# A graph network kernel: the sorted destinations in five pieces, the weights one a step, the join ahead of the input's scales, and layer 0 begun without a barrier

### What is the reference?

```python
h = relu(_ln(x))
# first network: messages along the edges, averaged at their destination
msg = relu(concat([h[src], edge_attr]) @ W_msg + b_msg)
mean = segment_sum(msg, dst) / maximum(counts, 1)[:, None]
y = concat([h, mean]) @ W_upd + b_upd
x = x + relu(_ln(y) * gamma + beta + h)
# second network: three attention layers
h0 = x
h = relu(_ln(x)) @ Wemb
for l in range(3):
    Q, K, V = h @ Wq[l] + bq[l], h @ Wk[l] + bk[l], h @ Wv[l] + bv[l]
    score = exp(clip(sum_per_head(K[src] * Q[dst]) / sqrt(16), -5, 5))
    attn = segment_sum(V[src] * score, dst) / (segment_sum(score, dst) + 1e-6)
    h = _ln(h + attn @ Wo[l] + bo[l]) * ln1_g[l] + ln1_b[l]
    h = _ln(h + relu(h @ W1[l] + b1[l]) @ W2[l] + b2[l]) * ln2_g[l] + ln2_b[l]
out = h0 + h
```

### Which lines change?

The broadcast of the sorted destinations to all partitions is made in five pieces of 2,560, and `same` is built a piece at a time at steps 8, 28, 48, 68 and 88. The seventeen loads of the layers' weights are issued one a step from step 31 on. On VectorE the join of tile v - 6 stands ahead of the scales of the input tile v - 1. The folded biases are made in the update stage, at the chunk EC - 3. Layer 0's first five loads are issued in the drain of the update stage, each waiting for its own rows; the wait for all stores is kept for the first gather alone. Buffers of the layers are laid out so that the first ones do not overlap what the drain still uses, and TensorE's first steps of layer 0 wait for the drain's use of their PSUM banks.

```diff
-        TABLES_AT = 6
+        FOLD_AT = EC - 3
         u_place = {key: r for r, key in enumerate(u_order)}
         m_begun = {u_place["slot", c] - U_LAG: c for c in range(EC)}
+        piece_at = {u_place["slot", k * EC // PIECES] - U_LAG - 2: k for k in range(PIECES)}
+        weights_at = u_place["slot", 4]
+        rows_at = U_STEPS + 7
 
         def u_tile(v):
...
-            sp.dma_start(dst_sorted[:, :], dst_line[0:EROWS].partition_broadcast(P)).then_inc(dst_line_in, 16)
+            sp.dma_start(dst_piece[:, 1:PIECE + 1], dst_line[0:PIECE].partition_broadcast(P)).then_inc(dst_line_in, 16)
...
-            for t, v in ((wq[:, :, :], Wq.rearrange("l k f -> k l f")), (wk[:, :, :], Wk.rearrange("l k f -> k l f")),
-                         (wv[:, :, :], Wv.rearrange("l k f -> k l f")), (wo[:, :, :], Wo.rearrange("l k f -> k l f")),
-                         (w1[:, :, :], W1.rearrange("l k f -> k l f"))):
-                sp.dma_start(t, v).then_inc(weights_loaded, 16)
+
+            def load_piece(v):
+                k = piece_at.get(v)
+                if k:
+                    sp.wait_ge(tables_ready, 2 + k)
+                    sp.dma_start(dst_piece[:, :], dst_line[k * PIECE - 1:(k + 1) * PIECE].partition_broadcast(P)
+                                 ).then_inc(dst_line_in, 16)
+
+            weights = [(wq[:, :, :], Wq.rearrange("l k f -> k l f")), (wk[:, :, :], Wk.rearrange("l k f -> k l f")),
+                       (wv[:, :, :], Wv.rearrange("l k f -> k l f")), (wo[:, :, :], Wo.rearrange("l k f -> k l f")),
+                       (w1[:, :, :], W1.rearrange("l k f -> k l f"))]
             for l in range(L):
-                sp.dma_start(w2[:, l, :, :], W2[l].rearrange("(c k) f -> k c f", k=P)).then_inc(weights_loaded, 16)
-                sp.dma_start(g2_rows[:, l, :], ln2_g[l].partition_broadcast(P)).then_inc(weights_loaded, 16)
-                sp.dma_start(c_rows[:, l, :], ln2_b[l].partition_broadcast(P)).then_inc(weights_loaded, 16)
-                sp.dma_start(bo_rows[:, l, :], bo[l].partition_broadcast(P)).then_inc(weights_loaded, 16)
+                weights.append((w2[:, l, :, :], W2[l].rearrange("(c k) f -> k c f", k=P)))
+                weights.append((g2_rows[:, l, :], ln2_g[l].partition_broadcast(P)))
+                weights.append((c_rows[:, l, :], ln2_b[l].partition_broadcast(P)))
+                weights.append((bo_rows[:, l, :], bo[l].partition_broadcast(P)))
+
+            def load_weight(n):
+                if 0 <= n < len(weights):
+                    t, w = weights[n]
+                    sp.dma_start(t, w).then_inc(weights_loaded, 16)
+
+            def load_rows(v):
+                t = tile_of(v)
+                if t and t[1] == "dense":
+                    r, _, l, n = t
+                    if r < 8:
+                        sp.wait_ge(u["result"], U_STEPS)
+                    else:
+                        sp.wait_ge(f["normed"], r - 7)
+                    if l:
+                        w = place_of["dense", l - 1, n]
+                        sp.wait_ge(n_stored[w % 4], stores_before(w + 1, w % 4))
+                    else:
+                        w = u_place["node", n]
+                        sp.wait_ge(h_landed[w % 4], h_stores(w + 1, w % 4))
+                    sp.dma_start(flat(n_in[r % 8]), rows_of(tabs[l], "dense", n)).then_inc(n_loaded[r % 8], 16)
 
             for v in range(U_STEPS + U_DRAIN):
                 load_x(v + AHEAD)
...
+                load_piece(v + 12)
+                load_weight(v - weights_at)
                 store_x1(v - 7)
                 store_h(v - 12)
-            for q in range(4):
-                sp.wait_ge(n_stored[q], stores_before(0, q))
-                sp.wait_ge(h_landed[q], h_stores(U_STEPS, q))
-            sp.sem_inc(u["stored"], 1)
-
-            def load_rows(v):
-                t = tile_of(v)
-                if t and t[1] == "dense":
-                    r, _, l, n = t
-                    if r >= 8:
-                        sp.wait_ge(f["normed"], r - 7)
-                    if l:
-                        w = place_of["dense", l - 1, n]
-                        sp.wait_ge(n_stored[w % 4], stores_before(w + 1, w % 4))
-                    sp.dma_start(flat(n_in[r % 8]), rows_of(tabs[l], "dense", n)).then_inc(n_loaded[r % 8], 16)
+                if rows_at <= v < rows_at + AHEAD:
+                    load_rows(v - rows_at)
 
             def load_x1(v):
                 t = tile_of(v)
@@ -578,10 +598,13 @@
                         sp.dma_start(e_rinv[h * HD:(h + 1) * HD, :], inv_tab[k, h].partition_broadcast(HD)
                                      ).then_inc(a["inv_in"], 16)
 
-            for v in range(AHEAD):
-                load_rows(v)
             for v in range(STEPS + DRAIN):
...
-            for v in range(AHEAD):
-                load_rows(v)
             for v in range(STEPS + DRAIN):
                 load_rows(v + AHEAD)
+                if v == 2:
+                    for q in range(4):
+                        sp.wait_ge(n_stored[q], stores_before(0, q))
+                        sp.wait_ge(h_landed[q], h_stores(U_STEPS, q))
+                    sp.sem_inc(u["stored"], 1)
                 load_x1(v - 5)
...
-            wait_alone(pool, u["stored"], 1, pool_passed)
...
                     if k == 0:
                         wait_alone(pool, resolved_rows, 2 * 16 * EC * R, pool_passed)
+                        wait_alone(pool, u["stored"], 1, pool_passed)
...
+            def fold_biases(v):
+                if m_begun.get(v) == FOLD_AT:
+                    pe.wait_ge(weights_loaded, 16 * (5 + 4 * L))
+                    for l in range(L):
+                        for n, (w, b) in enumerate(((wq[:, l, :], VO), (wk[:, l, :], VO), (wv[:, l, :], VO),
+                                                    (w1[:, l, 0:P], VF2), (w1[:, l, P:2 * P], VF2))):
+                            at = 2 * (5 * l + n)
+                            mm = pe.matmul(ps[:, 6, at:at + 1], w, vec_cols[:, b * L + l:b * L + l + 1], start=True,
+                                           stop=True)
+                    mm.then_inc(folds_made, 1)
+
             pe.wait_ge(centered, 3)
             for v in range(U_STEPS + U_DRAIN):
                 turn_x(v - 3)
                 turn_message(v - 3)
                 project_update(v - 4)
                 project_message(v - 4)
+                fold_biases(v - 4)
                 embed(v - 10)
                 turn_x1(v - 9)
 
-            pe.wait_ge(u["stored"], 1)
-            pe.wait_ge(weights_loaded, 16 * (5 + 4 * L))
-            for l in range(L):
-                for n, (w, v) in enumerate(((wq[:, l, :], VO), (wk[:, l, :], VO), (wv[:, l, :], VO),
-                                            (w1[:, l, 0:P], VF2), (w1[:, l, P:2 * P], VF2))):
-                    at = 2 * (5 * l + n)
-                    mm = pe.matmul(ps[:, 7, at:at + 1], w, vec_cols[:, v * L + l:v * L + l + 1], start=True, stop=True)
-            mm.then_inc(folds_made, 1)
-            pe.wait_ge(folded_ready, 1)
-
             X, Y, Z = 5, 6, 7
 
...
-            act.wait_ge(u["stored"], 1)
...
-            def make_tables():
-                dve.wait_ge(dst_line_in, 32)
-                dve.tensor_tensor(same_next[:, :, :], dst_s[:, :, :], dst_next[:, :, :],
-                                  ALU.is_equal).then_inc(tables_ready, 1)
-                dve.wait_ge(tables_ready, 1)
-                dve.scalar_tensor_tensor(last_idx[:, :, :], same_next[:, :, :], float(SKIP), dst_s[:, :, :],
-                                         ALU.mult, ALU.add).then_inc(tables_ready, 1)
-                dve.memset(same[:, 0:1], 0.0)
-                dve.tensor_tensor(same[:, 1:EROWS], dst_sorted[:, 1:EROWS], dst_sorted[:, 0:EROWS - 1],
-                                  ALU.is_equal).then_inc(tables_ready, 1)
-                dve.wait_ge(tables_ready, 3)
+            def build_same(v):
+                k = piece_at.get(v)
+                if k is None:
+                    return
+                dve.wait_ge(dst_line_in, 16 * (k + 2))
+                if k == 0:
+                    dve.tensor_tensor(same_next[:, :, :], dst_s[:, :, :], dst_next[:, :, :],
+                                      ALU.is_equal).then_inc(tables_ready, 1)
+                    dve.wait_ge(tables_ready, 1)
+                    dve.scalar_tensor_tensor(last_idx[:, :, :], same_next[:, :, :], float(SKIP), dst_s[:, :, :],
+                                             ALU.mult, ALU.add).then_inc(tables_ready, 1)
+                    dve.memset(same[:, 0:1], 0.0)
+                at = k * PIECE
+                first = 0 if k else 1
+                dve.tensor_tensor(same[:, at + first:at + PIECE], dst_piece[:, 1 + first:PIECE + 1],
+                                  dst_piece[:, first:PIECE], ALU.is_equal).then_inc(tables_ready, 1)
...
+            def fold_rows(v):
+                if m_begun.get(v) != FOLD_AT:
+                    return
```

(95 more changed lines are left out.)

### What did one profiled run look like?

The page is one execution under the profiler, slowest core; times in us unless marked ns, Lnnn a source line. Parts: engine busy times, 40 slices in busy tenths (PEclk is TensorE's granted clock), DMA queues, the critical chain, the costliest instruction groups (busy, mean ns, idle before and its releaser), DMA issues.

```text
span 3608.2 us, 63185 instructions
## 1 busy us (share of the span) xinstructions
PE 3027.6 (84%) x16511; PEld 2167.4 (60%) x16511; DVE 2934.5 (81%) x8172; ACT 2530.6 (70%) x5695; POOL 2550.1 (71%) x2282
## 2 busy tenths in 40 slices
PE   6653777877778799999999999999999999999930
PEld 1212555655556567777777777777776666676620
DVE  8975999999998668888887788888878899999930
ACT  1323777777777788888888888888887777787720
POOL 2654888888882167878885788788857777777566
PEclk9996999999999999999999999999999999999965
DMA  2005344443434333333333433333335455555432
GB/s 82 1 1 169 120 131 130 127 132 123 130 123 125 116 106 102 116 112 105 113 112 105 119 106 113 112 112 106 114 104 159 143 150 144 148 146 149 136 104 79
DMA packets 276778, 417.47 MB, mean 116 GB/s; under 512 B 93922, under 2 KB 99058, under 8 KB 276196
## 3 DMA queue, kind: packets, MB, share of 16 engines
q1 hardware_dynamic: 234852, 349.17, 31.1%
q0 software_dynamic: 41600, 64.54, 6.8%
HBM read 244.12 MB, written 170.76 MB: 115 GB/s over the span
## 4 chain that ended last, share of the span: by engine, by line
PE 28%; DVE 27%; issue 17%; POOL 11%; ACT 7%; DMA 6%; SPq 3%; DVEq 0%; POOLq 0%; ACTq 0%
PE ps L1011 9%; DVE x_bn L324 5%; POOL n_out L764 4%; PE ps L1026 3%; PE ps L1025 3%; POOL n_scaled L759 3%; DVE x_sum L1453 3%; DVE n_norm L1704 3%; PE ps L988 3%; DVE n_bn L324 2%; DMA dst_rows<-h_tab,dst_place 2%; DVE x_out L1469 2%; DVE x_sum L1463 2%; POOL src_rows L748 2%; ACT L1166 2%
## 5 line engine op out<-in xcount | busy, mean ns | idle before, releaser
L759 POOL TENSOR_TENSOR n_scaled<-n_norm,g_rows 128x512 f32<-128x512 f32 x369 | 481.0, 1303 | 342.3 <-DVE n_norm L1704 339.1
L1011 PE MATMUL ps<-n_T,w 128*128 128x512 f32 x1476 | 703.8, 599 | 10.9 <-ACT n_relu L1238 10.8
L764 POOL TENSOR_TENSOR n_out<-n_scaled,c_rows 128x512 f32<-128x512 f32 x369 | 532.5, 1443 | 102.3 <-POOL n_scaled L759 102.3
L1215 ACT ACTIVATE n_norm<-n_in,n_sh,n_rs 128x128 f32<-128x128 f32 x1476 | 603.9, 482 | 0.0
L1025 PE MATMUL ps<-w,n_relu 128*128 128x128 f32 x2952 | 570.9, 275 | 0.0
L1026 PE MATMUL ps<-w,n_relu 128*128 128x128 f32 x2952 | 570.7, 275 | 0.0
L1238 ACT ACTIVATE n_relu<-ps,folded 128x512 f32<-128x512 f32 x738 | 462.1, 678 | 96.5 <-PE ps L1011 95.5
L1704 DVE TENSOR_SCALAR n_norm<-ps,n_bn,n_rs 128x128 f32<-128x128 f32 x1476 | 504.4, 404 | 13.5
L1025 PEld LDWEIGHTS ps<-w,n_relu 128*128 128x128 f32 x2952 | 446.0, 191 | 106.5 <-issue 106.5
L1011 PEld LDWEIGHTS ps<-n_T,w 128*128 128x128 f32 x1476 | 270.8, 192 | 312.6 <-issue 311.9
L1026 PEld LDWEIGHTS ps<-w,n_relu 128*128 128x128 f32 x2952 | 448.2, 192 | 0.0
(11 more groups left out here) (188 smaller groups left out, 6934.4 us busy)
## 6 DMA issues: line engine op xcount, KB each, us to landing
n_in<-h_tab SPq DMA_DIRECT2D x294, 256.0 KB, 2.7
h_tab<-n_out SPq DMA_DIRECT2D x246, 256.0 KB, 3.2
x_tab<-x_out SPq DMA_DIRECT2D x123, 256.0 KB, 3.6
h_tab<-h_out SPq DMA_DIRECT2D x123, 256.0 KB, 3.1
n_add<-x_tab SPq DMA_DIRECT2D x123, 256.0 KB, 3.1
x_in<-in_x SPq DMA_DIRECT2D x97, 256.0 KB, 2.7
out<-n_out SPq DMA_DIRECT2D x97, 256.0 KB, 2.5
e_rinv<-inv_tab SPq DMA_DIRECT2D x600, 32.0 KB
```

The lines of the kernel that those rows point to most:

```text
L759: pool.tensor_tensor(out=n_scaled[q][:, :, :], in0=n_norm2[q][:, :, :], in1=wide(g2_rows[:, l, :]), op=ALU.mult).then_inc(f["scaled"], 1)
L764: ins = pool.tensor_tensor(out=n_out[q][:, :, :], in0=n_scaled[q][:, :, :], in1=wide(c_rows[:, l, :]), op=ALU.add)
L1011: mm = pe.matmul(bank(1 + k), w1[:, l, k * P:(k + 1) * P], n_T[r % 4][:, :], start=True, stop=True)
L1215: ins = act.activation(n_norm[r % 4][:, j, :], n_in[r % 8][:, j, :], ACT.Identity, bias=n_sh[q][:, j:j + 1], scale=n_rs[q][:, j:j + 1])
```

### How long did it take before?

| | |
|---|---|
| median of 3 runs | 3617.44 us (3616.12 to 3623.81) |
| the profiled execution's own time, and its span | 3609.98 us, 3608.2 us |
| busy over the span: PE, DVE, ACT, POOL | 3027.6 (84%), 2934.5 (81%), 2530.6 (70%), 2550.1 (71%) |
| busy in 400 to 600 us: PE, DVE, ACT, POOL | 157.74, 180.64, 145.20, 164.00 |
| DMA of 295 to 300 us, while `dst_sorted` is filled | 430 GB/s |
| longest issue on the sync engine's queue (a weight load, L490) | 19.30 us, from 283.63 us |
| `same` on DVE (L1395), one instruction of 12,799 columns | 13.50 us, from 317.18 us |
| the parts of one join on DVE (L1463, L1469, x_bn) | 0.70, 0.70 and 0.76 us |

### Faster or slower?

Change in run time: -0.95%.

The changed kernel takes 3587.2 us in the median of 4 executions (3574.53 to 3591.56), the kernel before 3619.34 us beside it; the ratio is 0.9905 with a 95% interval of 0.9877 to 0.9933. That is 32 us faster. The forecast was 3537 us, with a range from 3515 to 3562, so the time lies outside it, on the slow side. The two profiled executions (3609.98 and 3574.53 us) are 9 and 13 us shorter than these medians, and 35.5 us apart.

What follows compares the result with a forecast made beforehand. The prediction took VectorE to set the pace in the update stage. Its terms, -20 (start), -47 (steady part), -11 and -3 (transition) and +2 (folds), summed to -79 us, giving 3537 us, range 3515 to 3562.

Steps and rivals of the forecast that it cites:

- VectorE sets the pace in the update stage: Update stage, 290 to 1250 us: VectorE was taken as the engine that bounds the stage.
- ScalarE would not take over: Steady part: ScalarE idles 142.2 us, 1.8 a step, waiting for VectorE's statistics, so it should not become the limit at once.
- The steady part: Update stage: with the join between, VectorE's wait on the input tile's deviation vanishes; 110 steps at 0.43 us, -47 us.
- The folds of the biases: Update stage: the folds move onto VectorE's busy stage, costing +2 us.
- The start: Update stage's start: nearly all of VectorE's 22.4 us wait on x_in, behind broadcast and weight loads, goes; -20 us.
- only cut in five, not saved: Update stage, VectorE: the comparisons are split into five pieces without saving their work; the bytes stay too.
- The transition: Update stage to layer 0: rows and folds ready earlier, first transposes at about 1251 instead of 1262.1 us; -11 us.
- less of the slow clock: Transition: first big matmuls take 3.43 us where later ones take 1.7; a further -3 us.
- The strongest way to end slower: Update stage and layer 0: wait moves, issues hold VectorE, layer 0 loses its lead; only -20 left, about 3630 us; slower 0.02.
- The 22 new issues: Update stage, risk: issues now standing between tile loads hold VectorE by 1.5 us each, +33 us.
- give back its earlier start: Layer 0, risk: it loses its earlier start again at its first gathers.
- the deviation's wait would only move behind the join: Steady part, risk: VectorE's wait on the deviation (43.4 us in 78 steps) stays, only later, after the join.

### Why was the prediction wrong?

**The main cause.** The forecast was 3537 us, the time is 3587.2 us. Of the missing 50 us, 47 are the gain expected from the reorder, that is, from putting VectorE's join of a finished tile ahead of the scales that wait for ScalarE's deviation. Up to step 100 GpSimd's queue was full: busy 492.06 us plus 106.9 us of gaps between its gathers, 599 of 600 us, before the change, from 400 to 1000 us. VectorE's idle 43.4 us on the deviation became 50.5 us on gathered edge rows. With GpSimd's index lookups, small gathers of its own, thinned from two a step to three for two steps, the changed kernel took 3533.98 us, and with the old order under the same lookups 3588.87 us. So the reorder is worth 55 us once GpSimd has room. At the old lookup rate it is worth nothing: the kernel before with the reorder alone came to 0.9995 of its time (0.9985 to 1.0005), and the changed kernel with the old order took 3585.12 us.

**"VectorE sets the pace in the update stage": the step that failed.** VectorE was busy for about 90% of the steady part, and one wait explained nearly all of the rest. The forecast looked for the next limit at ScalarE alone and had no term for GpSimd, which was busy for 82%. But the trace of the kernel before shows up to 0.3 us of "issue" ahead of nearly every gather of GpSimd, and with them its time was used up. Its wait for other engines was only 5.9 us in 600 us. The reading that ScalarE would not take over was right. VectorE's own busy time also held waits. The tiny x_sh instruction, 0.16 us when undisturbed, averaged 0.456 us before, 46 us over 156 of them, because it was held up beside GpSimd's x_based, the tile that GpSimd prepares for the join: all 58 long ones overlap one.

**The steady part: -47 us forecast, +11 us came.** The lead over the kernel before was 37.2 us at the first join, 18.3 at step 96, 13.0 at step 100 and 25.8 at the last. From step 24 to step 96 the changed kernel lost 18.7 us. With the old order put back the loss was 8.2 us. That is near the 10.1 us by which four gathers grew beside the pieces of the comparison, and the other 10.5 us belong to the order. Under the new order 39 of the 75 gathers of edge rows from 400 to 1000 us took on average 0.47 us more than 0.95, because they were held by the join's own second instruction on VectorE, x_out: each ended 0.81 to 0.82 us after x_out did. The queue was full, so a longer gather made the step longer. After the lookups end, at about step 100, the order gave 0.64 us a step, 6.28 to 5.64 us, more than the 0.43 us forecast. From step 96 to step 100 the changed kernel lost 5.3 us more. Of these 2.2 stay with the old order put back. The folds of the biases, forecast at +2 us, stand there and take VectorE 2.6 us, which would fit, but they were not run alone.

**The start: -20 us forecast.** The forecast priced VectorE's idle 22.4 us behind the long broadcast and the weight loads. That mechanism was right, and the size was too small at first sight: 37.2 us at the first tile. The wait went, but the comparison of the sorted destinations too left the start (13.5 us). That the comparisons are "only cut in five, not saved" was right for VectorE. It missed that each of the later four pieces also holds GpSimd up by 2.5 us (a gather of 3.46 us beside a piece of 2.82 us). Net of those 10.1 us the start gave about 27 us.

**The transition: -11 us forecast, 11.1 us measured** between the join of the last tile and layer 0's first expansion (its first big matmuls). The further 3 us for less of the slow clock did not come. TensorE's granted clock was 1.00 up to 1225 us and 0.70 and 0.61 in the two windows of 5 us after that, behind a stretch in which TensorE was busy 1.80 us in 5. The first expansion took 3.43 us again, twice the 1.72 us of the one ten microseconds later, so it ran at the lower of the clock's two levels (1.2 and 2.4 GHz). TensorE stood idle for 3.82 and 2.40 us before it, where it had been idle for 2.94, 5.04 and 2.40 us around the 30 small matmuls of the folds. By the windows the clock was down for some 7 us instead of some 20 (an estimate), but the first expansion still fell into it.

**The sum, by the profiled executions.** The start gave 37.2 us, the rest of the update stage lost 11.4, the transition gave 11.1, and 1.1 went again after it: 35.8 us.

**The strongest way to end slower** had three parts. The 22 new issues on the sync engine's queue (+33 us) cost nothing that the trace shows: VectorE has no wait on x_in from 280 to 400 us or from 400 to 1000 us. Layer 0 did not give back its earlier start. That the deviation's wait would only move behind the join is nearly what happened, but it moved to the gathered edge rows, and the reason was GpSimd's queue.

What stays open: why the changed kernel's executions spread over 17 us (3574.53 to 3591.56). The profiled one, with a span of 3572.4 us, is the fastest of them. The start and the transition are read from the traces and were not run alone. How much of GpSimd's longer gathers could be had back by another order of its calls was not tried. With fewer lookups the kernel came near the forecast time, but that is another change and does not bear the forecast out.

### What carries over to other kernels?

Before a wait of the busiest engine is priced as a gain, add up every other engine's busy time and its small "issue" gaps over the same stretch. An engine at 82% with 0.3 us between its gathers was full, and two engines at nearly the same limit must be relieved together. When a removed wait comes back under another name with about the same total (43.4 and 50.5 us here), follow its releaser's queue: here thinning that queue by a quarter of its lookups made the reorder worth 55 us.

### What did the runs show of the hardware?

VectorE's x_out, with two inputs in SBUF, was held while GpSimd's tensor_tensor x_based ran, and the profile shows that as a longer busy time, not as a wait. The timelines of both engines in the kernel after, one step (start us, us):

```profile
600.38 0.68 DVE L1504 TENSOR_TENSOR x_sum<-x_sum,x_based 128x512 f32<-128x512 f32 x1
601.08 1.84 DVE L1510 SCALAR_TENSOR_TENSOR x_out<-x_sum,x_in 128x512 f32<-128x512 f32 x1
```

```profile
601.08 1.28 POOL L722 TENSOR_TENSOR x_based<-x_norm,beta_row 128x512 f32<-128x512 f32 x1
```

From 400 to 1000 us all 19 x_out that overlap an x_based took 1.84 to 1.86 us, and the other 56 took 0.69 to 0.77 us. The Trainium skill, page "SBUF — State Buffer", section "Who interferes with whom", says that a VectorE instruction with two SBUF inputs contends with a GpSimd instruction that reads SBUF; this trace agrees (1.84 against 0.69 us).

The other direction was not expected. A gather that GpSimd issues was held for the length of a comparison on VectorE:

```profile
618.09 2.82 DVE L1436 TENSOR_TENSOR same<-dst_piece 128x2560 bf16<-128x2560 int32 x1
```

```profile
618.28 3.46 POOL L698 DMA_INDIRECT m_src<-in_x,src_idx  x1 [0.16 <-issue]
```

Alone, that gather takes 0.96 us; beside this comparison it ended 0.83 us after the comparison did. It was the same for all four pieces from 400 to 1000 us. The 39 long gathers of edge rows in the same stretch were held in the same way by x_out, a shorter instruction with two inputs in SBUF. Here is a gather of edge rows that began while x_out ran and ended 0.82 us after it, at 1.41 us in place of 0.94:

```profile
469.52 0.69 DVE L1510 SCALAR_TENSOR_TENSOR x_out<-x_sum,x_in 128x512 f32<-128x512 f32 x1
```

```profile
469.62 1.41 POOL L698 DMA_INDIRECT m_edge<-in_edge_attr,edge_idx  x1 [0.31 <-issue]
```

The same section of the Trainium skill says that a tensor_tensor did not stall a DMA in its probe, and infers the reason: it takes only the read interface, and descriptor generation needs the write interface. This trace shows the gather instruction held beside one, so the measurement decides here. What part of the gather is held, the reading of its indices from SBUF or the making of descriptors, no run here shows.
